# Cumulated step sizes spread over the partitions by a trip through DRAM instead of by matmuls

## The edit

TensorE's `rows` and their four fills a sequence go. Instead `add_up` makes one more product, the cumulated sums as 16 rows of 128 (one for each tile and head), VectorE copies them to SBUF, SyncE writes these 8 KB to DRAM and reads them back in four parts, each spread over all partitions (512 elements of 4 bytes on each of 128 partitions, 256 KB a part). `exponentials` reads the result from SBUF. On TensorE `mix(b, 0)` now comes before `grow(b, 0)`, and `add_up(b + 1)` before the router's turn; on VectorE `gate(b, 0)` comes before `advance(b, 0)`, and `keep_sums(b + 1)` before `gate(b, 2)`. The tap weights are made in place, two router buffers are laid into another one, and the chains of semaphores of an engine are merged into one.

```diff
     for b in range(-1, SEQS + 1):
-        if now:
-            yield "rows", b, 2
-            yield "rows", b, 3
...
-            yield "rows", b + 1, 0
             yield "cb", b + 1, 0
-            yield "rows", b + 1, 1
...
+        acs_rows, rows = sb("acs_rows", [KH, P]), sb("rows", [P, KH, P])
...
+            def spread_rows(b):
+                sp.wait_ge(acs_rows_ready, b + 1)
+                sp.dma_start(rows_dram[b % 2].rearrange("(r i) -> r i", i=P), acs_rows[:, :]).then_inc(rows_out, 16)
+                sp.wait_ge(rows_out, 16 * (b + 1))
+                for k in range(TILES):
+                    now = slice(k * HEADS * P, (k + 1) * HEADS * P)
+                    if b:
+                        sp.wait_ge(gap_ready, (b - 1) * TILES + k + 1)
+                    sp.dma_start(rows[:, k * HEADS:(k + 1) * HEADS, :].rearrange("p h i -> p (h i)"),
+                                 rows_dram[b % 2][now].rearrange("(o i) -> o i", o=1).broadcast_to([P, HEADS * P])
+                                 ).then_inc(rows_in[k], 16)
+
             for b in range(3):
                 load(b)
+            spread_rows(0)
+            spread_rows(1)
             for b in range(1, SEQS):
                 if b + 2 < SEQS:
                     load(b + 2)
+                if b + 1 < SEQS:
+                    spread_rows(b + 1)
                 route.write_rows(b - 1)
...
-            def rows(b, k):
-                up = fills.claim(pe, ("rows", b, k))
-                if k == 0:
-                    pe.wait_ge(a_ready, b + 1)
-                for h in range(HEADS):
-                    col = k * HEADS + h
-                    last = pe.matmul(up[:, tile(h)], a[b % 2][:, col:col + 1].broadcast_to([P, P]), c.upto[:, :],
-                                     start=True, stop=True)
-                last.then_inc(filled, 1)
-
...
             def add_up(b):
                 up = fills.claim(pe, ("sums", b, 0))
                 pe.wait_ge(a_ready, b + 1)
+                pe.matmul(up[0:KH, 2 * KH:2 * KH + P], a[b % 2][:, :], c.upto[:, :], start=True, stop=True)
                 pe.matmul(up[:, 0:KH], c.upto[:, :], a[b % 2][:, :], start=True, stop=True)
...
                 if now:
-                    rows(b, 2)
+                    mix(b, 0)
                     grow(b, 0)
-                    mix(b, 0)
-                    rows(b, 3)
...
+                if nxt:
+                    add_up(b + 1)
                 if b >= 1:
                     route.turn(b - 1, fills.claim(pe, ("route_xn", b - 1, 0)))
                 if nxt:
                     turn_b(b + 1)
-                    add_up(b + 1)
...
                 if nxt:
-                    rows(b + 1, 0)
                     compare(b + 1)
-                    rows(b + 1, 1)
...
             def exponentials(b, k):
-                rows_up = up(("rows", b, k))
+                act.wait_ge(rows_in[k], 16 * (b + 1))
+                rows_now = rows[:, k * HEADS:(k + 1) * HEADS, :]
                 if k:
...
-                    act.activation(flat(reach[m % 2][:, :, :]), rows_up[:, :], ACT.Exp).then_inc(reach_ready, 1)
+                    act.activation(reach[m % 2][:, :, :], rows_now, ACT.Exp).then_inc(reach_ready, 1)
...
             def keep_sums(b):
+                if b:
+                    dve.wait_ge(rows_out, 16 * b)
+                    dve.sem_inc(passed, 1)
+                dve.tensor_copy(acs_rows[:, :], sums_up[0:KH, 2 * KH:2 * KH + P]).then_inc(acs_rows_ready, 1)
...
                     weigh_scores(b, 1)
+                    gate(b, 0)
                     advance(b, 0)
-                    gate(b, 0)
...
                     advance(b, 2)
                     measure(n + 1)
-                    gate(b, 2)
                 if nxt:
                     keep_sums(b + 1)
+                if now:
+                    gate(b, 2)
```

More of the change, by code:

```diff
@@ L338, in __init__ @@
         self.left = sb("left", [P, T2, E])
-        self.hi8, self.lo8 = sb("hi8", [P, T2, GROUPS, 4]), sb("lo8", [P, T2, GROUPS, 4])
+        self.hi8, self.lo8 = (self.left[:, k * TILES:(k + 1) * TILES, :].rearrange("p a e -> p (a e)").rearrange(
+            "p (a g e) -> p a g e", a=T2, g=GROUPS) for k in range(2))
         self.hi4, self.lo4, self.lo4b = (sb(n, [P, T2, GROUPS, 2]) for n in ("hi4", "lo4", "lo4b"))
@@ L1044, in fill_order @@
             yield "z", b + 1, 0
+        if nxt:
+            yield "sums", b + 1, 0
         if b >= 1:
@@ L1048, in fill_order @@
             yield "b_tok", b + 1, 0
-            yield "sums", b + 1, 0
         if b >= 2 and b % 2 == 0:
@@ L1057, in fill_order, with scan_and_route @@
             yield "x_tok", b + 1, 1
-            yield "rows", b + 1, 0
             yield "cb", b + 1, 0
-            yield "rows", b + 1, 1
     yield "counts", STEPS - 1, 0
-def scan_and_route(nc, x, c, wt, before, rt):
+def scan_and_route(nc, x, c, wt, before, rt, rows_dram):
     with ExitStack() as ctx:
@@ L1081, in scan_and_route @@
         part = [[sb(f"part{p}{k}", [P, TILES, P]) for k in range(CHAINS)] for p in range(2)]
-        tap_w, a_neg = sb("tap_w", [P, TAPS, D_IN]), sb("a_neg", [P, HEADS])
+        a_neg = sb("a_neg", [P, HEADS])
         xT = [sb(f"xT{p}", [P, TAPS - 1 + SEQ]) for p in range(2)]
@@ L1105, in scan_and_route @@
         y_up, grow_up, out_up = bank("y_up"), bank("grow_up"), bank("out_up")
-        (prepared, joined, part_chain, norm_chain, var_ready, rstd_chain, rstd_ready, normed, xT_ready, filled) = (
-            sem(n) for n in ("prepared", "joined", "part_chain", "norm_chain", "var_ready", "rstd_chain", "rstd_ready",
+        (prepared, joined, vector_chain, pool_chain, var_ready, rstd_ready, normed, xT_ready, filled) = (
+            sem(n) for n in ("prepared", "joined", "vector_chain", "pool_chain", "var_ready", "rstd_ready",
                              "normed", "xT_ready", "filled"))
         landed = [sem(f"landed{p}") for p in range(2)]
-        (b_chain, b_conved, c_tapped, c_chain, c_conved, bT_ready, cT_ready, b_tok_ready, xf_ready, z_ready,
+        acs_rows_ready, rows_out = sem("acs_rows_ready"), sem("rows_out")
+        rows_in = [sem(f"rows_in{k}") for k in range(TILES)]
+        (b_conved, c_tapped, c_conved, bT_ready, cT_ready, b_tok_ready, xf_ready, z_ready,
          x_tok_ready) = (
-            sem(n) for n in ("b_chain", "b_conved", "c_tapped", "c_chain", "c_conved", "bT_ready", "cT_ready",
+            sem(n) for n in ("b_conved", "c_tapped", "c_conved", "bT_ready", "cT_ready",
                              "b_tok_ready", "xf_ready", "z_ready", "x_tok_ready"))
-        (dt_chain, v_ready, u_ready, a_ready, sums_kept, decays_ready, reach_ready, gap_ready, decay_ready, cb_ready, score_ready,
+        (v_ready, u_ready, a_ready, sums_kept, decays_ready, reach_ready, gap_ready, decay_ready, cb_ready, score_ready,
          xdt_ready, xend_ready, c_scaled_ready) = (
-            sem(n) for n in ("dt_chain", "v_ready", "u_ready", "a_ready", "sums_kept", "decays_ready", "reach_ready",
+            sem(n) for n in ("v_ready", "u_ready", "a_ready", "sums_kept", "decays_ready", "reach_ready",
                              "gap_ready", "decay_ready", "cb_ready", "score_ready", "xdt_ready", "xend_ready", "c_scaled_ready"))
@@ L1124, in emptied @@
         def emptied(kind, b, k):
-            return {"rows": (gap_ready, b * TILES + k + 1), "xn": (xT_ready, b + 1), "steps": (v_ready, b + 1),
+            return {"xn": (xT_ready, b + 1), "steps": (v_ready, b + 1),
                     "feature": (c_tapped if k else b_conved, b + 1), "x": (xf_ready, HALVES * b + k + 1),
@@ L1171, in _ @@
             route = RoutePool(pool, rt)
-            rstd_links, c_links = Chain(pool, rstd_chain), Chain(pool, c_chain)
+            link = Chain(pool, pool_chain).link
             def inverse_root(b):
@@ L1178, in inverse_root @@
                     pool.sem_inc(passed, 1)
-                rstd_links.link(pool.tensor_tensor(rstd[:, :], var[:, :], c.minus_half[:, :], ALU.pow))
+                link(pool.tensor_tensor(rstd[:, :], var[:, :], c.minus_half[:, :], ALU.pow))
                 pool.tensor_tensor(shift[:, :], negmean[:, :], rstd[:, :], ALU.mult).then_inc(rstd_ready, 1)
@@ L1187, in add_taps @@
                     if j:
-                        c_links.link(last)
+                        link(last)
                 last.then_inc(c_conved, 1)
@@ L1308, in project_x @@
                 for j in range(TAPS):
-                    last = pe.matmul(up[:, :], tap_w[:, j, m * P:(m + 1) * P], xT[b % 2][:, j:j + SEQ],
+                    last = pe.matmul(up[:, :], wt.tap_b[:, j, m * P:(m + 1) * P], xT[b % 2][:, j:j + SEQ],
                                      start=(j == 0), stop=(j == TAPS - 1))
@@ L1510, in exponentials @@
                 for h in range(HEADS):
-                    last = act.activation(decay[n % 2][:, h, :], rows_up[:, tile(h)], ACT.Relu, scale=-1.0,
```

(24 more changed lines are left out.)

## The program it belongs to

```python
a = dt * A                                             # step sizes, (tokens, heads)
A_cs = cumsum(a, over the tokens of the chunk)
Lmat = where(causal, exp(A_cs[i] - A_cs[j]), 0)
scores = (C @ B.T) * Lmat * dt[j]
y = scores @ x
states = einsum(dt * exp(A_cs[end] - A_cs), B, x)      # what each chunk adds to the state
prevs = scan(s * exp(A_cs[end]) + states)              # state ahead of each chunk
y = y + (C @ prevs) * exp(A_cs)
y = rmsnorm((y + x * D) * silu(z)) @ out_proj.T
```

## The kernel as it stood

| | before |
|---|---|
| median of the runs | 1283.7 us |
| profiled execution, its own time | 1280.94 us |
| span of the profiled execution | 1279.2 us |
| mean granted TensorE clock | 0.801 of full speed |
| scan | about 323 to 650 us of the span |
| TensorE busy, 430 to 470 us | 34.65 us of 40 |
| VectorE busy, 430 to 470 us | 26.16 us of 40 |
| ScalarE busy, 430 to 470 us | 27.55 us of 40 |
| 256 KB read from DRAM (ssm_part), issue to landing | 3.5 us |
| 256 KB written to DRAM (table), issue to landing | 2.4 us |

### One profiled run, no edit

How to read it: one execution, slowest core, us unless ns; L and a number is a source line. 1 busy time by engine, 2 the same in 40 slices (tenths; PEclk the granted TensorE clock), 3 DMA queues, 4 the chain that set the end, 5 groups by cost and what they waited for, 6 DMA issues and landing times. The chain is left out here.

```text
span 1279.2 us, 15147 instructions
## 1 busy us (share of the span) xinstructions
PE 824.7 (64%) x4480; PEld 524.3 (41%) x4484; DVE 724.4 (57%) x2407; ACT 373.4 (29%) x823; POOL 675.2 (53%) x663
## 2 busy tenths in 40 slices
PE   3325655552688887887733655555199777878697
PEld 3313333321465565555622333333155443434355
DVE  5875434311466667687555543422275299898552
ACT  3311111111566676747611111111022112221121
POOL 4437888884344554547433788888310366574110
PEclk9998676666799998989755766665599798898799
DMA  7125545543100000000011444444320000000001
GB/s 239 48 71 136 110 97 104 113 101 62 33 1 25 6 21 26 26 9 17 9 25 49 78 89 81 83 76 70 78 66 0 1 1 0 1 0 0 9 25 34
DMA packets 84365, 64.65 MB, mean 51 GB/s; under 512 B 16961, under 2 KB 81345, under 8 KB 84289
## 3 DMA queue, kind: packets, MB, share of 16 engines
q1 hardware_dynamic: 59424, 42.69, 11.4%
q0 software_dynamic: 24576, 20.99, 10.7%
q10 hardware_dynamic: 288, 0.07, 0.0%
HBM read 38.09 MB, written 25.62 MB: 50 GB/s over the span
## 5 line engine op out<-in xcount | busy, mean ns | idle before, releaser
L742 POOL DMA_INDIRECT sums<-moe_y,moe_rows x128 | 208.2, 1627 | 46.0 <-issue 30.4
L725 POOL DMA_INDIRECT moe_xg<-table,moe_rows x128 | 128.1, 1001 | 61.0 <-issue 31.2
L824 DVE TENSOR_TENSOR moe_h<-moe_bank,moe_sil 128x128 f32<-128x128 f32 x64 | 18.6, 291 | 174.4 <-ACT moe_sil L984 174.4
L878 PE MATMUL moe_bank<-ident,moe_xg 128*128 128x128 f32 x128 | 38.5, 397 | 120.9 <-DMA moe_xg<-table,moe_rows 120.7
L953 ACT ACTIVATE moe_xgT<-moe_bank 128x256 f32<-128x256 f32 x64 | 24.6, 384 | 241.4 <-PE moe_bank L878 241.4
L117 POOL TENSOR_TENSOR ffn_norm_rstd<-ffn_norm_var,minus_half 128x4 f32<-128x4 f32 x16 | 16.2, 1010 | 126.7 <-DVE ffn_norm_var L110 126.7
L831 DVE TENSOR_SCALAR moe_y<-moe_bank,moe_xg 128x128 f32<-128x128 f32 x128 | 40.3, 347 | 74.9 <-PE moe_bank L937 65.9
L1930 PE MATMUL att_sums_up<-att_vk,upto 128*128 128x512 f32 x128 | 73.9, 707 | 11.5 <-DVE att_weighted L2038 10.6
L1226 POOL TENSOR_TENSOR ssm_rms<-ssm_ms,minus_half 128x1 f32<-128x1 f32 x32 | 21.8, 682 | 100.0 <-DVE ssm_ms L1710 100.0
L917 PE MATMUL moe_bank<-moe_xgT,moe_w 128*64 128x128 f32 x512 | 58.9, 369 | 22.7 <-ACT moe_xgT L953 22.7
L878 PEld LDWEIGHTS moe_bank<-ident,moe_xg 128*128 128x128 f32 x128 | 16.9, 185 | 135.3 <-DMA moe_xg<-table,moe_rows 134.1
(11 more groups left out here) (264 smaller groups left out, 2179.7 us busy)
## 6 DMA issues: line engine op xcount, KB each, us to landing
moe_w<-in_w SPq DMA_DIRECT2D x64, 192.0 KB, 2.5
sums<-zeros SPq DMA_DIRECT2D x44, 192.0 KB, 2.7
table<-route_xn SPq DMA_DIRECT2D x16, 256.0 KB, 2.4
ssm_part<-sums SPq DMA_DIRECT2D x16, 256.0 KB, 3.5
ffn_part<-sums SPq DMA_DIRECT2D x16, 256.0 KB, 3.1
table<-route_score SPq DMA_DIRECT2D x8, 256.0 KB, 2.5
moe_xg<-table,moe_rows POOLq DMA_INDIRECT x128, 2.7
sums<-moe_y,moe_rows POOLq DMA_INDIRECT x128, 3.4
```

What stands on the lines that cost most here:

```text
L725: pool.indirect_dma_start(xg[p][k][:, :], None, moe.table[:, :], bass.IndirectOffsetOnAxis(ap=rows[:, e:e + 1], axis=0)).then_inc(gathered ...
L742: pool.indirect_dma_start(moe.sums[k][:, :], bass.IndirectOffsetOnAxis(ap=rows[:, e:e + 1], axis=0), y[r % 2][k][:, :], None, compute_op=A ...
L878: last = pe.transpose(gathered_up[:, k * P:(k + 1) * P], xg[p][k][:, 0:P], c.ident[:, :])
```

## Expected

The prediction took ScalarE as the limit at the seams: 6 us (low clock) + 4 (SBUF reads) - 5 (removed matmuls) = 5 us slower, less about 2 for earlier sums and gating; it forecast 1287 us, range 1271 to 1297.

## Timing with the edit

New time over old: 1.0182, so slower.

The changed kernel takes 1304.4 us, the median of 4 runs (1303.4 to 1305.5), against 1283.4 us for the kernel before: a ratio of 1.0182, with a 95% interval of 1.0157 to 1.0207. It is 21 us slower, outside the range of the prediction.

The account below looks back on a forecast made before the run.

Parts of the forecast that it names:

- ScalarE is the limit at the seam between two sequences: In the 7 us before mixing starts, ScalarE is busy 6.94 us; removing 3.5 us of matmuls there only widens TensorE's wait.
- The 5 us that the prediction wanted to get back: Eight matmuls after the first mix: 2.1 us less 0.85 us of moved growth, 1.2 us in each of four seams.
- the low clock would spread to every seam: TensorE idling some 5 us at every seam brings the low clock to the other four: 1.5 us each, 6 us in all.
- earlier sums and earlier gating give back about 2 us: Sums and gating done earlier in the changed order were to take about 2 us off the 5 us slowdown.
- moving the first growth behind the mix on TensorE costs 0.85 us in each of four seams: State growth moved behind the mix on TensorE takes 0.85 us off the 2.1 us given back in each of four seams.
- ScalarE's reads from SBUF instead of PSUM cost 4 us: ScalarE reading rows from SBUF at seams: some 12 slower operations, 0.5 us a sequence, 4 us in all.
- the 47 ns that the prediction took from another instruction: Extra time per ScalarE operation reading SBUF: the exponential took 630 ns from SBUF, 583 from PSUM.
- the way through DRAM is hidden: About 2.5 us to write and 3.5 us to read, started some 10 us before use, so it should cost nothing.

## Review

### Why the prediction was right in direction and too small

The prediction was 1287 us, slower by about 4; measured were 1304.4 us, slower by 21. The main cause of the outcome is an item that the prediction booked as a small gain: on VectorE the gate of the first tile was put ahead of the copy of the first state. With that one swap undone in the changed kernel the ratio to the kernel before fell from 1.0182 to 1.0069, about 14 us; made alone in the kernel before, it gave 1.0085, about 11 us.

- **That ScalarE is the limit at the seam between two sequences, so that removing most of TensorE's rows products gives nothing there: right.** After the change TensorE idles 5.83 us ahead of the first mix, and ScalarE is busy 4.94 of 5 us there. With the old order of work on both engines, the changed kernel has a ratio of 1.0077, and 1.0088 when TensorE makes the 16 products a sequence again, which nothing reads: taking 4.6 us of matmuls out of each sequence brought nothing that can be measured. The 5 us that the prediction wanted to get back, 1.2 in each of four seams, did not show.
- **That the low clock would spread to every seam: right, but it is not a cost that can be added.** The granted clock of the scan fell from 0.91 to 0.81, and its time at half clock grew from 53 to 119 us. The prediction took 6 us for it. In the new order, having TensorE make the unread products again raised the clock to 0.91 and gave 9 us net of their own work (1.0182 to 1.0113). In the old order it raised the clock from 0.82 to 0.89 and gave nothing. The Trainium skill, "TensorE: Matmul & The Clock Gate", Part 1, has the throttled state as the default that activity releases; this trace agrees that the clock falls after idle time (5 us with 0.04 us busy, then 0.50), but shows it at 0.50 for 12 us in which TensorE was busy throughout.
- **That earlier sums and earlier gating give back about 2 us: this is the step that failed.** The earlier gate cost about 14 us. It put 1.9 us of VectorE's work ahead of the copy of the state: from the measuring of the last tile to that copy 0.84 us became 2.76 us. TensorE's second growth (what the second tile adds to the state) needs the bank which that copy empties, and it stands in a stretch in which TensorE is otherwise full. At a seam with the low clock the second growth started 1.6 us later and the sequence took 39.07 instead of 35.65 us; at two seams with the full clock it cost 0.2 us each. So where it costs, the swap and the low clock go together: the clock makes VectorE reach the copy late, and the swap makes it later. In the changed kernel this is shown in part: with the copy first again, the second growth started 1.5 to 2.0 us earlier at three of six seams, whose sequences gained 7.6 us, and no earlier at the other three, whose sequences gained 3.3 us. The prediction counted only what the earlier gate gives, without a price for the copy that moves back, and named nobody who waits for it.
- **That moving the first growth behind the mix on TensorE costs 0.85 us in each of four seams, 3.4 us: not resolved.** In the changed kernel with VectorE's swap undone the ratio is 1.0069, with TensorE's undone too 1.0077. In the kernel before, both swaps gave 1.0130 and VectorE's alone 1.0085, which leaves some 6 us for TensorE's, with intervals that overlap.
- **That ScalarE's reads from SBUF instead of PSUM cost 4 us: the right mechanism; 4 us by the traces, 8 us by the times.** In the kernel with the old order and the products made again, letting ScalarE read the products from PSUM took the ratio from 1.0088 to 1.0028, 0.6% or 8 us, with 3 to 13 us inside the intervals. The scans of the two profiled executions differ by 3.8 us; the first of them ran 6.6 us under its kernel's median. Per operation it is 16 ns on the Relu (371 to 387) and 32 ns on the Exp (583 to 615), less than the 47 ns that the prediction took from another instruction. The Trainium skill, "VectorE: DVE Perf Modes", in its section on the TRN2 errata, says that operations of VectorE and ScalarE with their source in SBUF pay a fixed extra latency each; the difference here has that sign, but it isn't the same for both (16 and 32 ns). Four Relus a tile together went from 1.14 to 1.26 us.
- **That the way through DRAM is hidden: right.** In the scan of the changed kernel no idle time of ScalarE was ended by a transfer, though the four reads of 256 KB took 4.2 us each from issue to landing, not 3.5. With the old order and ScalarE reading the products from PSUM, what is left of the change (the way through DRAM, the earlier sums, the merged semaphores) costs 0.28%, 3.6 us.

Sum on the changed kernel: 14 us for VectorE's swap, 8 us for reads from SBUF (4 us by the traces), some 4 us for what is left with the way through DRAM, and nothing for the removed work make 26 us, where 21 us were measured. The parts were measured on different kernels and do not simply add. One pair stays open: with the products made again and the rows through DRAM, the new order cost only 1.0113 - 1.0088 = 0.25%, within the intervals of nothing, while in the kernel before both swaps cost 1.3%. The low clock doesn't explain this, since the granted clock of the scan was high with both orders there (0.91 and 0.89), and no run isolates the cause. How the 11 to 14 us split between the first delay and what it causes later in a sequence wasn't settled either.

### What to carry to other kernels

Ask of each engine's stretch whether the removed work was ended by somebody else's wait; if so, its removal gives idle time. Here TensorE's longer idle time at the seams took the clock of the scan from 0.91 to 0.81, which cost 9 us in one order of work and nothing measurable in the other. In a swap of two instructions, cost the one that moves back with the same care as the one that moves forward: look for who waits for it, above all when it empties a buffer that is there only once. And when data moves from PSUM to SBUF, count the small operations that read it on the engine that is the limit.

### What was not expected of the hardware

- After about 5 us of idle time the clock stayed at 0.50 for 12 us although TensorE was busy in all of them (474 to 486 us), and came back only then; at other seams of the same kernel it was low for a shorter time.
- ScalarE's Relu on 128x128 took 371 ns with its source in PSUM and 387 ns from SBUF, its Exp on 128x512 583 and 615 ns; in a chain of such operations this was worth 0.6% of the kernel.
- With the old order of work, 16 products of TensorE more or less in each sequence did not change the time of the kernel (1.0088 and 1.0077). And the changed kernel, with 240 matmul instructions fewer, kept TensorE busy as long as the one before (826.2 and 824.7 us).
